# Gated cross-attention with feed-forward: which engine makes the low parts of the output weights

## The chip, the cores and the metric

The kernel runs on one core of a Trainium2 chip. The metric is device time in microseconds (us) of one launch, the median of several executions. Beside it stands one profiled execution, from whose trace all single durations come. Engines: TensorE (PE; PEld is its weight load), VectorE (DVE), ScalarE (ACT), GpSimd (POOL), SyncE (SP, which issues all loads and stores here).

## The reference

Eight sequences of 128 rows and 512 columns, float32. Attention has 32 query heads in 8 groups, each group with one key and value head, head size 128.

```
q = rope(layernorm(x) @ wq);  k = rope(ctx @ wk);  v = ctx @ wv
w = softmax(mask(q k^T / sqrt(128)))
x = x + tanh(g_x) * (concat(w v) @ wo)
x = x + tanh(g_f) * ((silu(h Wg^T) * (h Wu^T)) @ Wd^T),   h = layernorm(x)
```

## The kernel before, in words

A float32 product is made of three faster ones. Every operand is split into a high part, rounded to the matmul type fp32r (ScalarE, an activation Copy), and a low part, the exact rest (a subtraction, `whole - high`, also written as fp32r). `product` then adds high x high, high x low and low x high (lines 305 to 307).

The attention runs in 8 passes (`g`, one per group), each over 8 units (`b`, one sequence each); unit number u = 8 g + b. Every engine has its own program, an order written out by hand, and they meet only in semaphores. In unit u TensorE does, in this order: `project_out(u-1)` (12 matmuls, 4 heads, weights `wo_hi` and `wo_lo` of the pass of u-1), `weigh_values(u)`, `spread_probs(u+1)`, `scores(u+3)`, in odd passes `project_v` for the pair of passes that follows, and `project_rope` of one query block of the next pass; in units 0 and 4 of a pass also of a key block. Passes 0, 2, 4 and 6 are called even here. Pass 7 has no `project_rope`. After the attention comes the feed-forward part, 22 steps of gate, up and down products, which the change does not touch.

The other engines' share of unit u, in order:

- ScalarE: in unit 0 of a pass the four high parts `wo_hi` (each once the last product that reads the old one is done: `wo_done` of `project_out(u-1)`, head by head), then `take_outputs(u)` (`ot_hi`), `take_probs(u+1)` (`pt_hi`), the four exponentials of u+3 (they wait for `row_max(u+3)`), two copies that swap the halves of a rotary block (`swap`, lines 577 and 578), and high parts of later weights.
- VectorE: `add_out(u-1)` (writes `acc`, line 795), `split_outputs(u)` (`ot_lo`), `split_probs(u+1)` (`pt_lo`), in odd passes `split_v`, `row_max(u+3)` (lines 775 and 778), `rope_cos` (`rope_c`, line 755), `invert_sums(u+3)`, `rope_sin` (`rope_s`, line 759); in units 0 and 4 a second rotary pair. `rope_cos` waits for `swap` and for the rotation before it on GpSimd. All low parts have line 702, as one helper records them.
- GpSimd: in unit 0 of a pass four subtractions for `wo_lo` (line 920), then `normalise(u+3)` (`prob`, line 953, once `invert_sums(u+3)` is done), the rotations `k_rot` and `q_rot` (line 948), and the low parts of later weights (`wq_lo`, `wk_lo`, `wv_lo`, line 920). So when a pass begins, GpSimd may still have `prob`, `q_rot` and `wq_lo` of the unit before to do.

TensorE needs `ot_lo(u)` and `add_out(u-1)` for `project_out(u)`, the first thing in unit u+1; and the `rope_cos` of a rotary block for the block after next, since there are two PSUM banks for them.

Weights come in blocks of 128 x 512 through a ring of 8 buffers (`raw`). SyncE loads block n once the low part of block n - 8 is done. VectorE makes the low parts of the first 3 blocks (semaphore `w_lo_dve_ok`), GpSimd those of all others (`w_lo_ok`).

Of the kernel before, what the change touches and what calls it, by code (L numbers as in the profile page):

```python
# [15 lines left out]
RING = 8  # L16


def gated_cross_attention_block(
# [16 lines left out]
    G = wk.shape[0]  # L36
    HPG = wo.shape[1]
# [14 lines left out]
    def rope_units(g, b):  # L52

        if g + 1 == G:
            return []
        half, h = b // HALF, b % HALF
        units = [(g + 1, half, 0)] if h == 0 else []
        return units + [(g + 1, half, 1 + h)]

    def late_weights(g, b):  # L60

        if b == 0 and g + 1 < G:
            return [("q", g + 1, 3)]
        if b in (1, 2) and g % 2 == 0 and g // 2 + 1 < PAIRS:
            return [("v", g // 2 + 1, b - 1)]
        if b >= 5 and g + 2 < G:
            return ([("k", g + 2, 0)] if b == 5 else []) + [("q", g + 2, b - 5)]
        if 1 <= b <= 5 and g == G - 1:
            return [[("gate", 0, 0), ("up", 0, 0), ("gate", 1, 0), ("up", 1, 0), ("down", 0, 0)][b - 1]]
        return []  # L70

    def step_weights(t):
        blocks = [("down", t + 1, 0)] if t + 1 < STEPS else []
        return blocks + ([("gate", t + 2, 0), ("up", t + 2, 0)] if t + 2 < STEPS else [])


    blocks = [("v", 0, 0), ("v", 0, 1), ("k", 0, 0)] + [("q", 0, h) for h in range(HPG)]
# [6 lines left out]
        blocks += step_weights(t)  # L84
    block_no = {blk: n for n, blk in enumerate(blocks)}
    assert len(block_no) == len(blocks)
    DVE_BLOCKS = 3

    with ExitStack() as ctx:
        def sb(name, shape, dt=F32):  # L90
# [2 lines left out]
        def sem(name):  # L93
            return ctx.enter_context(nc.semaphore(name))
# [73 lines left out]
        w_hi_ok, w_lo_ok, w_lo_dve_ok = sem("w_hi_ok"), sem("w_lo_ok"), sem("w_lo_dve_ok")  # L168
# [28 lines left out]
        def c_raw(b):  # L197
            return q_rot[:, b // HALF, b % HALF, :]
# [17 lines left out]
        def weight(blk, hi):  # L216
# [10 lines left out]
            at = ("gate", "up", "down").index(kind) * DM  # L227
            return (fw_hi if hi else fw_lo)[n % 2][:, at:at + DM]

        block = ctx.enter_context(nc.Block())  # L230

        @block.sync
        def _(sp):
            def load_c(b):
                sp.dma_start(c_raw(b), ctx_t[b].rearrange("p k r -> p (k r)")).then_inc(c_in[b], 16)

            def load_x(b):
                sp.dma_start(acc[:, b, :], x[b]).then_inc(x_in[b], 16)

            def load_w(blk):  # L240
                n = block_no[blk]
                kind, i, m = blk
                if n >= RING:
                    if n - RING < DVE_BLOCKS:
                        sp.wait_ge(w_lo_dve_ok, n - RING + 1)
                    else:
                        sp.wait_ge(w_lo_ok, n - RING - DVE_BLOCKS + 1)
                if kind == "q":
                    of = wq[i, m]
                elif kind == "k":  # L250
                    of = wk[i]
                elif kind == "v":
                    of = wv[i, m]
                elif kind == "o":
                    of = wo[i, m]
                else:
                    of = w_ffn[i % FC, ("gate", "up", "down").index(kind)]
                sp.dma_start(raw[:, n % RING, :], of).then_inc(w_in[n % RING], 16)

            def store(b):  # L260
                sp.wait_ge(y_ok, b + 1)
                sp.dma_start(out[b], acc[:, b, :]).then_inc(out_stored, 16)

            sp.dma_start(idn[:, :], ident).then_inc(ident_in, 16)
            load_c(0)
            load_w(("v", 0, 0))
            load_w(("v", 0, 1))
            for b in range(1, HALF):
                load_c(b)
            load_w(("k", 0, 0))  # L270
            for b in range(HALF):
                load_x(b)
            for b in range(HALF, B):
                load_c(b)
            sp.dma_start(tables[:, :, :], rope.rearrange("n p r -> p n r")).then_inc(tables_in, 16)
            for h in range(HPG):
                load_w(("q", 0, h))
            for b in range(HALF, B):
                load_x(b)
            sp.dma_start(bound[:, :, :], mask).then_inc(mask_in, 16)  # L280
            sp.dma_start(gate_in[:, :], gates).then_inc(gates_in, 16)
            load_w(("k", 1, 0))
            for h in range(3):
                load_w(("q", 1, h))
            for g in range(G):
                for h in range(HPG):
                    load_w(("o", g, h))
                for b in range(B):
                    for blk in late_weights(g, b):
                        load_w(blk)  # L290
            for t in range(STEPS):
                for blk in step_weights(t):
                    load_w(blk)
                if t == FC + 1:
                    for b in range(HALF):
                        store(b)
            for b in range(HALF, B):
                store(b)
            sp.wait_ge(out_stored, 16 * B)

        @block.tensor
        def _(pe):
# [4 lines left out]
                return pe.matmul(out_ps, ll, rh, start=False, stop=last)  # L307

            def weights_ready(blk):
                n = block_no[blk]  # L310
                if n < DVE_BLOCKS:
                    pe.wait_ge(w_lo_dve_ok, n + 1)
                else:
                    pe.wait_ge(w_lo_ok, n - DVE_BLOCKS + 1)

            def context_ready(b):
                if b in C_DVE:
# [382 lines left out]
        def _(dve):  # L700
# [61 lines left out]
            def rotate(unit):  # L762
                rope_cos(unit)
                rope_sin(unit)
# [19 lines left out]
            def split_probs(u):  # L784
                dve.wait_ge(pt_hi_ok, u + 1)
                sub(pt_lo[:, :], ps_pt[:, :], pt_hi[:, :]).then_inc(pt_lo_ok, 1)

            def split_outputs(u):
                dve.wait_ge(ot_hi_ok, u + 1)
                sub(ot_lo[:, :], ps_o[:, :], ot_hi[:, :]).then_inc(ot_lo_ok, 1)  # L790
# [73 lines left out]
            for g in range(G):  # L864
                for b in range(B):
                    u = g * B + b
                    units = rope_units(g, b)
                    if u == 0:
                        rotate(units[0])
                        split_outputs(0)  # L870
                        split_probs(1)
                        row_max(3)
                        rope_cos(units[1])
                        invert_sums(3)
                        rope_sin(units[1])
                        continue
                    add_out(u - 1)
                    split_outputs(u)
                    if u + 1 < UNITS:
                        split_probs(u + 1)  # L880
                    if g % 2 == 1 and g // 2 + 1 < PAIRS:
                        split_v(g // 2 + 1, b)
                    if u + 3 < UNITS:
                        row_max(u + 3)
                    if units:
                        rope_cos(units[0])
                    if g == G - 1 and b >= 1:
                        ln_last(b - 1)
                    if u + 3 < UNITS:
                        invert_sums(u + 3)  # L890
                    if units:
                        rope_sin(units[0])
                    for unit in units[1:]:
                        rotate(unit)
                    if g == G - 1 and b >= 3:
                        last_xn(b - 3)
# [3 lines left out]
            for t in range(STEPS):  # L900
# [9 lines left out]
                if t % FC == FC - 1:  # L910
                    for r in range(HALF):
                        b = t // FC * HALF + r
# [5 lines left out]
        def _(pool):  # L918
# [7 lines left out]
            def split_w(blk):  # L926
                n = block_no[blk]
                pool.wait_ge(w_hi_ok, n + 1)
                sub(weight(blk, False), raw[:, n % RING, :], weight(blk, True)).then_inc(w_lo_ok, 1)
# [53 lines left out]
            for g in range(G):  # L983
                for b in range(B):
                    u = g * B + b
                    if b == 0:
                        for h in range(HPG):
                            split_w(("o", g, h))
                    units = rope_units(g, b)
                    if u == 0:  # L990
                        rotate(units[0])
                        units = units[1:]
                    if u + 3 < UNITS:
                        normalise(u + 3)
                    for unit in units:
                        rotate(unit)
                    for blk in late_weights(g, b):
                        split_w(blk)
                    if g == G - 1 and b >= 1:
                        ln_last(b - 1)  # L1000
# [64 lines left out]
```

## Time and profile before

| | |
|---|---|
| median of 3 runs | 796.03 us (795.22 to 797.96) |
| profiled execution | 797.04 us, its span 795.2 us |
| busy in the span | PE 97%, DVE 52%, ACT 50%, POOL 51% |
| passes | begin near 68 (pass 0) and 564 us (pass 7); feed-forward from about 600 us |

The span is what the trace covers; 1.84 us of the execution lie around it. A busy PE is not PE at its peak, since matmuls overlap in the records: those of 128x512 are shown with about 0.39 us each and start 0.23 us apart.

### The profile page before, as it was taken

To read this page: it belongs to the slowest core of one execution; us is meant where nothing else is said; L and a number is where in the kernel's file an instruction comes from. 1 tells how busy PE (TensorE), PEld (TensorE's weight loads), DVE (VectorE), ACT (ScalarE), POOL (GpSimd) and SP (SyncE) were. 2 spreads that over 40 slices of the span, in tenths; PEclk is the share of its full clock that TensorE was granted. 3 is DMA by queue.
4 is the path that set the end of the run, shared out by engine and by line. 5 is a ranking of instruction groups with operands and counts; after the bars stand their busy time and mean duration, and the time that the engine had idled before them with its cause. 6 is when DMAs were issued, how large, how long until landed. Compare 5 with 4: busy or idle time off the path is not lost.

```text
span 795.2 us, 11003 instructions
## 1 busy us (share of the span) xinstructions
PE 770.6 (97%) x3944; PEld 651.7 (82%) x3944; DVE 413.3 (52%) x701; ACT 394.0 (50%) x1050; POOL 407.8 (51%) x315
## 2 busy tenths in 40 slices
PE   7897999999999999999999999999798999999998
PEld 7785888888888888888888888888677888888886
DVE  6955656555456556555565555565576322232223
ACT  5655556545654664555556546545454433324231
POOL 4556536624555474257457234733577554645551
PEclk9997999999999999999999999999899999999999
DMA  9412101200120120012002001200110233352301
GB/s 317 136 41 67 31 10 40 80 1 10 59 66 14 40 80 1 1 41 80 28 27 80 14 1 40 80 1 1 53 41 27 80 101 98 93 159 85 111 30 53
DMA packets 25492, 46.12 MB, mean 58 GB/s; under 512 B 2912, under 2 KB 3552, under 8 KB 25440
## 3 DMA queue, kind: packets, MB, share of 16 engines
q1 hardware_dynamic: 25440, 45.43, 19.1%
q8 instruction: 32, 0.52, 0.3%
q14 instruction: 20, 0.16, 0.1%
HBM read 43.32 MB, written 2.10 MB: 57 GB/s over the span
## 4 chain that ended last, share of the span: by engine, by line
PE 66%; DVE 16%; ACT 8%; POOL 6%; issue 3%; DMA 1%; SPq 0%; ACTq 0%; DVEq 0%; POOLq 0%
PE bank L305 20%; PE bank L307 20%; PE bank L306 20%; PE bank L384 4%; ACT prob L589 4%; POOL wo_lo L920 3%; DVE rope_c L755 3%; PE bank L393 2%; DVE nmax L778 2%; DVE rope_s L759 2%; DVE bank L775 2%; DVE ot_lo L702 2%; ACT swap L578 2%; POOL q_rot L948 2%; DVE pt_lo L702 1%
## 5 line engine op out<-in xcount | busy, mean ns | idle before, releaser
L953 POOL TENSOR_TENSOR prob<-prob,rinv 128x512 f32<-128x512 f32 x64 | 87.2, 1363 | 244.1 <-DVE rinv L782 243.9
L589 ACT ACTIVATE prob<-bank,nmax 128x128 f32<-128x128 f32 x256 | 90.5, 366 | 163.8 <-DVE nmax L778 163.8
L755 DVE TENSOR_TENSOR rope_c<-bank,tables 128x512 f32<-128x512 f32 x80 | 55.3, 691 | 200.0 <-ACT swap L578 164.2
L920 POOL TENSOR_TENSOR c_lo<-raw,c_hi 128x512 fp32r<-128x512 f32 x66 | 92.2, 1420 | 78.9 <-ACT c_hi L559 78.9
L305 PE MATMUL bank<-wo_hi,ot_hi 128*128 128x512 f32 x256 | 103.2, 403 | 11.4 <-DVE ot_lo L702 6.6
L305 PE MATMUL bank<-xn_hi,wq_hi 128*128 128x512 f32 x256 | 103.3, 404 | 0.0
L307 PE MATMUL bank<-wo_hi,ot_lo 128*128 128x512 f32 x256 | 101.7, 397 | 0.0
L306 PE MATMUL bank<-wo_lo,ot_hi 128*128 128x512 f32 x256 | 101.7, 397 | 0.0
L306 PE MATMUL bank<-xn_lo,wq_hi 128*128 128x512 f32 x256 | 100.5, 393 | 0.0
L307 PE MATMUL bank<-xn_hi,wq_lo 128*128 128x512 f32 x256 | 100.5, 392 | 0.0
L948 POOL TENSOR_TENSOR q_rot<-rope_c,rope_s 128x512 f32<-128x512 f32 x64 | 82.9, 1295 | 30.8 <-DVE rope_s L759 30.8
L559 ACT ACTIVATE c_hi<-raw 128x512 fp32r<-128x512 f32 x66 | 39.2, 623 | 95.1 <-PE bank L307 95.1
L305 PEld LDWEIGHTS bank<-wo_hi,ot_hi 128*128 128x128 f32 x256 | 49.0, 191 | 25.1 <-DVE ot_lo L702 9.0
L305 PE MATMUL bank<-xn_hi,c_hi 128*128 128x512 f32 x176 | 68.8, 391 | 0.0
L307 PE MATMUL bank<-xn_hi,c_lo 128*128 128x512 f32 x176 | 68.5, 389 | 0.0
L306 PE MATMUL bank<-xn_lo,c_hi 128*128 128x512 f32 x176 | 68.5, 389 | 0.0
L384 PE MATMUL bank<-k_rot,q_rot 128*128 128x128 f32 x512 | 67.3, 275 | 0.0
L577 ACT ACTIVATE swap<-bank 64x512 f32<-64x512 f32 x80 | 47.6, 595 | 32.4 <-DVE rope_s L759 24.0
L384 PEld LDWEIGHTS bank<-k_rot,q_rot 128*128 128x128 f32 x512 | 62.1, 192 | 0.1
L307 PEld LDWEIGHTS bank<-wo_hi,ot_lo 128*128 128x128 f32 x256 | 49.2, 192 | 10.6
L306 PEld LDWEIGHTS bank<-wo_lo,ot_hi 128*128 128x128 f32 x256 | 49.3, 192 | 9.6
L307 PEld LDWEIGHTS bank<-xn_hi,wq_lo 128*128 128x128 f32 x256 | 48.4, 189 | 10.7
(95 smaller groups left out, 1673.8 us busy)
## 6 DMA issues: line engine op xcount, KB each, us to landing
raw<-in_w_ffn SPq DMA_DIRECT2D x66, 256.0 KB, 2.6
raw<-in_wq SPq DMA_DIRECT2D x32, 256.0 KB, 2.7
raw<-in_wo SPq DMA_DIRECT2D x32, 256.0 KB, 2.7
q_rot<-in_ctx_t SPq DMA_DIRECT2D x8, 256.0 KB, 5.6
raw<-in_wv SPq DMA_DIRECT2D x8, 256.0 KB, 2.7
raw<-in_wk SPq DMA_DIRECT2D x8, 256.0 KB, 2.8
acc<-in_x SPq DMA_DIRECT2D x8, 256.0 KB, 6.8
out<-acc SPq DMA_DIRECT2D x8, 256.0 KB, 2.1
```

The lines of the kernel that those rows point to most:

```text
L305: pe.matmul(out_ps, lh, rh, start=first, stop=False)
L306: pe.matmul(out_ps, lh, rl, start=False, stop=False)
L307: return pe.matmul(out_ps, ll, rh, start=False, stop=last)
L384: mm = pe.matmul(ps_s[u % 2][:, h * P:(h + 1) * P], q_rot[:, half, h, r], k_rot[:, half, r], start=True, stop=True)
L559: act.activation(weight(blk, True), raw[:, n % RING, :], ACT.Copy).then_inc(w_hi_ok, 1)
L577: act.activation(swap[0:P // 2, :], ps[P // 2:P, :], ACT.Copy)
L589: e = act.activation(prob[:, u % 2, h, :], ps_s[u % 2][:, h * P:(h + 1) * P], ACT.Exp, bias=nmax[:, u % 2, h:h + 1], scale=-1.0, accum_out ...
L702: return dve.tensor_tensor(out_lo, whole, f32(hi), ALU.subtract)
L755: dve.tensor_tensor(heads(rope_c[:, :]), heads(ps_rope[n % 2][:, :]), over_heads(cos_k if unit[2] == 0 else cos_q), ALU.mult).then_inc(cos ...
L920: return pool.tensor_tensor(out_lo, whole, f32(hi), ALU.subtract)
L948: pool.tensor_tensor(rotated(unit), rope_c[:, :], rope_s[:, :], ALU.add).then_inc(rot_ok, 1)
L953: pool.tensor_tensor(p4, p4, rinv[:, u % 2, :].unsqueeze(2).broadcast_to([P, HPG, P]), ALU.mult).then_inc(prob_ok, 1)
```

## The change

The four low parts `wo_lo` of a pass are subtracted by VectorE instead of GpSimd, ahead of all else that VectorE does in unit 0 of that pass, `add_out(u-1)` included. Whoever waits for the low part of a weight block (TensorE for its products, SyncE for the ring buffer) now asks `weight_split` which of the two semaphores counts the block and how far. Which loads there are and their order stay as they were.

```diff
-    DVE_BLOCKS = 3
+    dve_blocks = [("v", 0, 0), ("v", 0, 1), ("k", 0, 0)] + [("o", g, h) for g in range(G) for h in range(HPG)]
+    pool_blocks = [blk for blk in blocks if blk not in dve_blocks]
...
+        def weight_split(blk):
+
+            if blk in dve_blocks:
+                return w_lo_dve_ok, dve_blocks.index(blk) + 1
+            return w_lo_ok, pool_blocks.index(blk) + 1
...
         # SyncE, load_w
                 if n >= RING:
-                    if n - RING < DVE_BLOCKS:
-                        sp.wait_ge(w_lo_dve_ok, n - RING + 1)
-                    else:
-                        sp.wait_ge(w_lo_ok, n - RING - DVE_BLOCKS + 1)
+                    sp.wait_ge(*weight_split(blocks[n - RING]))
...
             def weights_ready(blk):
-                n = block_no[blk]
-                if n < DVE_BLOCKS:
-                    pe.wait_ge(w_lo_dve_ok, n + 1)
-                else:
-                    pe.wait_ge(w_lo_ok, n - DVE_BLOCKS + 1)
+                pe.wait_ge(*weight_split(blk))
...
         # VectorE, the loop over passes and units
                 for b in range(B):
                     u = g * B + b
                     units = rope_units(g, b)
+                    if b == 0:
+                        for h in range(HPG):
+                            split_w(("o", g, h))
                     if u == 0:
...
         # GpSimd, the loop over passes and units
                     u = g * B + b
-                    if b == 0:
-                        for h in range(HPG):
-                            split_w(("o", g, h))
                     units = rope_units(g, b)
```

## Rows read from the trace of the kernel before

**Rows 1.** The page's part 4, the chain by line.

```profile
PE bank L305 20%; PE bank L307 20%; PE bank L306 20%; PE bank L384 4%; ACT prob L589 4%; POOL wo_lo L920 3%; DVE rope_c L755 3%; PE bank L393 2%; DVE nmax L778 2%; DVE rope_s L759 2%; DVE bank L775 2%; DVE ot_lo L702 2%; ACT swap L578 2%; POOL q_rot L948 2%; DVE pt_lo L702 1%
```

**Rows 2.** Waits of TensorE's matmuls: total us, times, longest us.

```profile
PE bank L305 <- POOL wo_lo L920: 4.5, 3, 4.1
```

**Rows 3.** Timeline, kernel start: start us, us, engine, line, operation, tiles, count, [idle, releaser].

```profile
7.38 0.69 DVE L702 TENSOR_TENSOR wv_lo<-raw,wv_hi 128x512 fp32r<-128x512 f32 x1 [1.28 <-ACT wv_hi L559]
8.16 2.99 POOL L920 TENSOR_TENSOR c_lo<-q_rot,c_hi 128x512 fp32r<-128x512 f32 x2 [7.33 <-ACT c_hi L533]
...
8.69 1.30 DVE L702 TENSOR_TENSOR c_lo<-q_rot,c_hi 128x512 fp32r<-128x512 f32 x1 [0.62 <-ACT c_hi L533]
...
10.04 1.66 DVE L702 TENSOR_TENSOR wk_lo<-raw,wk_hi 128x512 fp32r<-128x512 f32 x1
```

**Rows 4.** Timeline, start of pass 2, GpSimd.

```profile
211.06 1.40 POOL L953 TENSOR_TENSOR prob<-prob,rinv 128x512 f32<-128x512 f32 x1 [5.01 <-DVE rinv L782]
212.42 1.30 POOL L948 TENSOR_TENSOR q_rot<-rope_c,rope_s 128x512 f32<-128x512 f32 x1
...
214.93 5.03 POOL L920 TENSOR_TENSOR wo_lo<-raw,wo_hi 128x512 fp32r<-128x512 f32 x4
```

**Rows 5.** Timeline, start of pass 2, ScalarE, VectorE and TensorE.

```profile
210.74 2.18 ACT L559 ACTIVATE wo_hi<-raw 128x512 fp32r<-128x512 f32 x4
...
211.48 0.75 DVE L795 SCALAR_TENSOR_TENSOR acc<-bank,gate_tanh,acc 128x512 f32<-128x512 f32 x1
...
214.63 0.69 DVE L775 TENSOR_TENSOR bank<-bank,bound 128x512 f32<-128x512 f32 x1
...
218.85 0.69 DVE L755 TENSOR_TENSOR rope_c<-bank,tables 128x512 f32<-128x512 f32 x1 [2.80 <-ACT swap L578]
...
222.74 0.69 DVE L755 TENSOR_TENSOR rope_c<-bank,tables 128x512 f32<-128x512 f32 x1 [2.23 <-POOL k_rot L948]
...
224.60 0.68 DVE L702 TENSOR_TENSOR ot_lo<-bank,ot_hi 128x512 fp32r<-128x512 f32 x1
...
231.94 0.68 DVE L702 TENSOR_TENSOR ot_lo<-bank,ot_hi 128x512 fp32r<-128x512 f32 x1
...
225.56 0.39 PE L305 MATMUL bank<-wo_hi,ot_hi 128*128 128x512 f32 x1
...
233.07 0.39 PE L305 MATMUL bank<-wo_hi,ot_hi 128*128 128x512 f32 x1
```

**Rows 6.** Timeline, second unit of passes 1 and 3, VectorE and TensorE.

```profile
148.03 0.68 DVE L702 TENSOR_TENSOR ot_lo<-bank,ot_hi 128x512 fp32r<-128x512 f32 x1
...
151.63 0.39 PE L305 MATMUL bank<-wo_hi,ot_hi 128*128 128x512 f32 x1
...
291.96 0.68 DVE L702 TENSOR_TENSOR ot_lo<-bank,ot_hi 128x512 fp32r<-128x512 f32 x1
...
294.35 0.39 PE L305 MATMUL bank<-wo_hi,ot_hi 128*128 128x512 f32 x1
```

**Rows 7.** Timeline, start of pass 7.

```profile
564.27 0.74 DVE L795 SCALAR_TENSOR_TENSOR acc<-bank,gate_tanh,acc 128x512 f32<-128x512 f32 x1
...
567.85 0.77 PE L305 MATMUL bank<-wo_hi,ot_hi 128*128 128x512 f32 x1 [4.14 <-POOL wo_lo L920]
```

**Rows 8.** Timeline 64 to 74; then windows: us, TensorE busy (instructions), PEclk, DMA share, GB/s.

```profile
64.12 0.50 PE L305 MATMUL bank<-pt_hi,v_hi 128*128 128x512 f32 x1 [2.01 <-DVE pt_lo L702]
...
70.87 1.64 DVE L759 TENSOR_TENSOR rope_s<-swap,tables 128x512 f32<-128x512 f32 x1
72.43 0.68 DVE L702 TENSOR_TENSOR ot_lo<-bank,ot_hi 128x512 fp32r<-128x512 f32 x1
...
73.16 0.80 PE L305 MATMUL bank<-wo_hi,ot_hi 128*128 128x512 f32 x1 [3.30 <-DVE ot_lo L702]
...
65.20:68.30 3.10, 3.10 (x10) 0.50 0.00 0
...
73.10:78.60 5.50, 5.44 (x13) 0.50 0.32 96
```

## The prediction

> **What bounds the kernel now.** I read the chain that ended last first [rows 1]: three TensorE lines hold 20% each, and the rest is small shares of VectorE, ScalarE and GpSimd, among them 3% for the very instruction that moves. So TensorE bounds most of the span, but there are stretches where the chain leaves it. The waits come next [rows 2]: the matmuls waited only 4.5 us in all for `wo_lo`, 4.1 of them once. That is nearly all that an earlier `wo_lo` can give back. The question is then what the other engines pay, so I read the timeline of one pass start in an even pass, engine by engine [rows 4, 5], the same place in odd passes [rows 6] and in the last pass [rows 7], and TensorE's clock where it had waited [rows 8].
>
> What is to be seen there: in a unit VectorE goes around a ring with the others: `row_max`, then ScalarE's exponentials and `swap`, then `rope_c`, `rope_s`, `acc`, `ot_lo`, `pt_lo`, and `row_max` again. Its order is fixed, so what delays `row_max` delays everything behind it. Two `ot_lo` stand 231.94 - 224.60 = 7.34 us apart, TensorE's units 233.07 - 225.56 = 7.51 us [rows 5]. In even passes the ring is thus almost as long as TensorE's work, and makes up 0.17 us a unit. From the start of an `ot_lo` to the matmul that waited for it 0.73 us pass (72.43 to 73.16) [rows 8]; for the one at 224.60 the result is there at 225.33 and TensorE takes it at 225.56, so VectorE is 0.23 us ahead. In odd passes TensorE also projects the values: the same two instructions leave 294.35 - 291.96 - 0.73 = 1.66 us in pass 3, and 151.63 - 148.03 - 0.73 = 2.87 us in pass 1 [rows 6].
>
> **What the change costs and gives, step by step.**
>
> *Removed.* Four GpSimd subtractions a pass, 5.03 us in a row [rows 4]. Behind them `normalise` and the `k` rotation stood waiting. But `normalise(u+3)` also waits for ScalarE's exponentials, and these for `row_max`: in pass 2 the two releases fall together (row_max's `rope_c` at 218.85, GpSimd free near 219.9). I credit 0.3 us, out of `rope_c` to `rope_c` 3.89 us [rows 5], for the end of that queue. No DMA is added; the ring slots come free when the split is done, within some us of the old time, and a load is far shorter than the pass, so that costs nothing.
>
> *Added.* Four subtractions on VectorE, each with both inputs in SBUF. Alone such a one takes 0.69 us [rows 3], and the next can start 0.08 before its end, as `ot_lo` at 72.43 does before the `rope_s` that began at 70.87 and took 1.64 is over [rows 8]: 0.60 a piece. Beside GpSimd it does not: at the start of the kernel `c_lo` took 1.30 and `wk_lo` 1.66 us on VectorE while GpSimd did two of its own, which took 2.99 together [rows 3]. The order fits exact alternation: GpSimd 8.16 to 9.43, VectorE to 9.99, GpSimd to 11.15, VectorE to 11.70. So the two engines wait each other out, with some 0.57 us for a VectorE turn and 1.16 for a GpSimd turn. The Trainium skill, "SBUF — State Buffer", section "Who interferes with whom", states this rule: a VectorE instruction with two SBUF inputs and a GpSimd one that reads SBUF exclude each other for a whole instruction. The trace agrees with its 1.66 against 0.69; by the rule and by the row the sum is the same, and it speaks against this change. Against it stands "GPSIMD Engine Reference", which has VectorE as the place for such two-input work at about half the time: true of 0.69 against a quarter of 5.03, and by it alone the change would be the first rival below.
>
> Is GpSimd busy when VectorE arrives? Yes. VectorE comes to the place at 211.48, where `acc` now starts [rows 5]. ScalarE's first `wo_hi` is ready at about 211.4, the others follow every 0.54, so they do not hold it. GpSimd has `prob` (since 211.06), `q_rot` and then `wq_lo` (between the end of `q_rot`, 213.72, and the `wo_lo` at 214.93) to do one after another [rows 4]. Turns: `prob` to 212.46, subtraction to 213.03, `q_rot` to 214.19, subtraction to 214.76, `wq_lo` to 215.92, subtraction to 216.49, last one alone to about 217.1. That is 5.6 us for four.
>
> *Moved.* `acc` starts at 217.1 instead of 211.48. VectorE had 1.2 us of idle time before `ot_lo`, so of 5.6 us the ring feels less: 217.1 + 0.66 + 0.60 + 0.60 puts `row_max` at 218.95 instead of 214.63, 4.3 us late. The shift goes through the exponentials and both swaps (all wait for `row_max` in ScalarE's order); less the 0.3 from above, the second `rope_c` and the `ot_lo` behind it come 4.0 us late in an even pass. TensorE has 0.23 us for it: it stands about 3.8 us more, in three pieces (project_out at once 0.4, the rotary product behind `cos_ok` 0.7, the next project_out the rest, about 2.7). The ring cannot make this up at 0.17 us a unit.
>
> *The clock.* After a wait of 2.01 us before 64.12 the granted clock was at its lower level (0.50) from 65.2 to 68.3, after 3.30 us before 73.16 from 73.1 to 78.6 [rows 8]. That cost about half of 3.1 and of 5.5 us. The wait of 2.7 us lies between these, so I add 2.0 us to TensorE in each even pass (0 and 2.7 are the ends).
>
> Odd passes 3 and 5: no rotation queue is shortened, shift 4.3 us. TensorE entered from an even pass and is 2.0 later by the clock while the ring is not (2.0 less the 0.23 of cover used up, 1.77), so the cover is 1.66 + 1.77 = 3.4 us, and 0.9 us is left. Without the clock step the cover is 1.66, and 2.7 us are left. Pass 1 has 2.87 of cover: 1.5 us. In odd passes the ring catches up behind TensorE's longer units, so nothing is carried on.
>
> Pass 0: `rope_s` at 70.87 took 1.64 us because it waited out a GpSimd subtraction, and TensorE waited for the `ot_lo` behind it [rows 8]. Now the subtractions are done in VectorE's own idle time while ScalarE works. I take -0.6 us. Pass 7: now TensorE waited 4.14 us for `wo_lo` and then kept GpSimd's pace [rows 7]. After: VectorE comes at 564.27, two GpSimd instructions are in its way, the four end at about 568.8, `acc` and `ot_lo` put the matmul at 570.1 to 570.2, and the 12 products then run at the lower clock (13 instructions in 5.5 us [rows 8], 0.43 each, to 575.3), where before they ran at GpSimd's pace of 5.03 / 4 a head (567.85 + 3 x 1.26 + 3 x 0.43 = 572.9). That is +2.3, an estimate, less 1.77 for the ring being ahead out of pass 6: +0.6.
>
> **Sum.** Pass 0 -0.6; pass 1 +1.5; passes 2, 4, 6 3 x 5.8 = +17.4; passes 3, 5 2 x 0.9 = +1.8; pass 7 +0.6. Together +20.7 us. Without clock steps in the even passes: -0.6 + 1.5 + 3 x 4.0 + 2 x 2.7 + 2.3 = +20.6; so the clock hardly matters for the sum. The profiled execution took 797.04 us, 1.84 more than its span of 795.2, and 1.0 over the median of 796.03. 797.04 + 20.7 = 817.7; beside the median, 816.7. I say 817. This case's own range, with a shift of 3.0 to 5.3 us in each pass start from 1 to 6, is 809 to 825.
>
> **Rivals.**
>
> *The subtractions go through at their own pace* (VectorE keeps the port from one to the next, GpSimd waits). Then four take 2.4 us, `row_max` comes 1.1 us late, the rotation gives 0.3 back: +0.8 in even passes, nothing in odd ones, where the rest of the waits for `wo_lo`, 4.5 - 4.1 = 0.4 us, vanishes [rows 2]. -0.6 + 2.4 - 0.4 = +1.4, so 797: no change. For it: 0.69 alone. Against: the alternation at 8.16 to 11.70, where VectorE's next subtraction did not get in ahead of GpSimd's. Chance 0.13.
>
> *Faster.* Besides that pace, TensorE starts pass 7 at 568 with its full clock: its 12 products, 0.23 apart, end at 570.8 instead of 572.9, -2.1; and the even passes' 0.8 is covered, for the queue behind `wo_lo` was worth more than 0.3. -0.6 - 0.4 - 2.1 = -3.1: 793. It decides if `row_max` is under 0.3 us late. Against: VectorE has only 1.2 us free there and four turns at 0.60 are 2.4. Chance 0.05.
>
> *Dearer.* The clock falls in the odd passes as well and the ring is not ahead after the even ones (it waits for TensorE somewhere I count as free): 3 x 6.7 + 2 x 4.2 + 1.5 + 2.3 - 0.6 = +31: 827. Chance 0.12.
>
> **Numbers.** Forecast case 0.70, free pace 0.13, dearer 0.12, faster 0.05. The range 802 to 828 leaves out the two light cases. A difference under 0.3% (2.4 us) cannot be told from none here: faster 0.05, same 0.12, slower 0.83.
>
> **What will show it.** The profile after: `wo_lo` on VectorE with a mean of 1.2 to 1.6 us, not 0.69 (wrong if near 0.7); `row_max` 4 us later after the start of each pass; TensorE waiting for `ot_lo` rather than for `wo_lo`, 2 to 3 us at the start of the third unit of passes 2, 4 and 6, under 2 us in odd passes; a granted clock of 0.5 for some us behind those waits; the feed-forward part unchanged. The prediction is wrong if GpSimd's `prob`, `q_rot` and `wq_lo` shift behind the subtractions instead of between them, or if VectorE makes up the delay before TensorE needs it.

## The result, and the profile after

| | before | after |
|---|---|---|
| median | 797.0 us (795.22 to 798.83, 4 runs) | 816.87 us (816.05 to 818.38, 4 runs) |
| ratio | | 1.0251 (95%: 1.0221 to 1.0282) |
| profiled execution, span | 797.04, 795.2 us | 817.15, 815.4 us |

2.5% slower: the interval of the ratio lies wholly above 1.02. Executions of one kernel differ in how often TensorE's granted clock falls (its mean over the span was 0.987 to 0.994 in the 21 executions of the kernel before beside run 1), so 1 to 2 us between two single traces can be chance, and the medians decide. First the page of the kernel after: the line of engines and the chain by line. They answer to [rows 1].

```profile
PE 777.8 (95%) x3944; PEld 655.3 (80%) x3944; DVE 449.3 (55%) x733; ACT 395.0 (48%) x1050; POOL 373.5 (46%) x283
...
PE bank L309 21%; PE bank L311 21%; PE bank L310 21%; DVE wo_lo L702 5%; PE bank L384 5%; ACT prob L589 3%; DVE rope_c L755 2%; PE bank L393 2%; DVE rope_s L759 2%; DVE ot_lo L702 2%; DVE nmax L778 1%; DVE acc L795 1%; DVE bank L775 1%; ACT swap L578 1%; POOL k_rot L951 1%
```

TensorE's share of busy time fell from 97% to 95%, and in the chain `wo_lo` has grown from 3% (GpSimd) to 5% (VectorE). Then the waits (total us, times, longest us), which answer to [rows 2]:

```profile
PE bank L305 <- DVE ot_lo L702: 6.6, 4, 3.3
...
POOL prob L956 <- DVE rinv L782: 293.1, 64, 8.3
...
PE bank L309 <- DVE ot_lo L702: 24.7, 15, 6.3
```

The first line is of the kernel before, the other two are of the kernel after. No wait of TensorE for `wo_lo` is left, so that much of the change did what it says: 4.5 us. TensorE now waits 24.7 us in 15 waits for `ot_lo`; before it was 6.6 us in 4 waits. And the instructions that moved, by tile (min, median and max in ns):

```profile
L702 DVE TENSOR_TENSOR wo_lo<-raw,wo_hi x32: 676/1532/1790, 67.5 to 585.2; 128x512 fp32r<-128x512 f32 x32
```

The median is 1.53 us and the mean 1.33 us (1.2 to 1.6 was forecast), where one subtraction by itself takes 0.69 [rows 3]. Now the start of pass 2 in the timeline. First GpSimd; the rows answer to [rows 4].

```profile
211.11 1.40 POOL L956 TENSOR_TENSOR prob<-prob,rinv 128x512 f32<-128x512 f32 x1 [4.99 <-DVE rinv L782]
212.47 1.75 POOL L951 TENSOR_TENSOR q_rot<-rope_c,rope_s 128x512 f32<-128x512 f32 x1
214.18 1.73 POOL L923 TENSOR_TENSOR wq_lo<-raw,wq_hi 128x512 fp32r<-128x512 f32 x1
```

`prob` is as long as before; `q_rot` took 1.75 us and `wq_lo` 1.73, where before they took 1.30 and 1.29. Each is longer by about 0.45 us, in which a subtraction of VectorE runs. Then VectorE, and TensorE's three waits there, which answer to [rows 5]:

```profile
211.52 5.54 DVE L702 TENSOR_TENSOR wo_lo<-raw,wo_hi 128x512 fp32r<-128x512 f32 x4
216.98 0.74 DVE L795 SCALAR_TENSOR_TENSOR acc<-bank,gate_tanh,acc 128x512 f32<-128x512 f32 x1
...
218.84 0.69 DVE L775 TENSOR_TENSOR bank<-bank,bound 128x512 f32<-128x512 f32 x1
...
223.05 0.69 DVE L755 TENSOR_TENSOR rope_c<-bank,tables 128x512 f32<-128x512 f32 x1 [2.80 <-ACT swap L578]
...
226.66 0.69 DVE L755 TENSOR_TENSOR rope_c<-bank,tables 128x512 f32<-128x512 f32 x1 [2.25 <-POOL k_rot L951]
...
228.52 0.68 DVE L702 TENSOR_TENSOR ot_lo<-bank,ot_hi 128x512 fp32r<-128x512 f32 x1
```

```profile
218.37 0.50 PE L309 MATMUL bank<-wo_hi,ot_hi 128*128 128x512 f32 x1 [0.16 <-DVE ot_lo L702]
...
223.80 0.50 PE L309 MATMUL bank<-xn_hi,wq_hi 128*128 128x512 f32 x1 [0.38 <-DVE rope_c L755]
...
229.26 0.69 PE L309 MATMUL bank<-wo_hi,ot_hi 128*128 128x512 f32 x1 [2.45 <-DVE ot_lo L702]
```

Four subtractions take 5.54 us: one after another they are recorded with 1.53, 1.79, 1.77 and 0.68 us, so three of them wait out a GpSimd instruction and the last, behind the end of `wq_lo`, does not. `acc` goes from 211.48 to 216.98, `row_max` (line 775) from 214.63 to 218.84, the first `rope_c` from 218.85 to 223.05, the second from 222.74 to 226.66, `ot_lo` of the second unit from 224.60 to 228.52: 4.2 us late at `row_max`, 3.9 at `ot_lo`. TensorE waits 0.16, 0.38 and 2.45 us, and takes that `ot_lo` 3.7 us later (229.26 for 225.56). The clock behind these waits (us, TensorE's busy time and instructions, PEclk, DMA share, GB/s), for [rows 8], in passes 2, 4 and 6 and in the last pass; the matmul is the one that waited in pass 6:

```profile
229.30:232.50 3.20, 3.20 (x8) 0.52 0.22 66
...
380.00:383.00 3.00, 3.00 (x8) 0.50 0.38 87
...
527.93 0.50 PE L309 MATMUL bank<-wo_hi,ot_hi 128*128 128x512 f32 x1 [2.45 <-DVE ot_lo L702]
...
528.00:532.00 4.00, 4.00 (x20) 1.00 0.25 66
618.20:621.60 3.40, 3.40 (x11) 0.55 0.24 69
```

Behind the 2.45 us of pass 2 it stood at its lower level (0.52 in this stretch) for about 3 us, and likewise in pass 4. Behind the same 2.45 us in pass 6 it stayed at 1.00. It fell once more at 618, behind a wait of 1.88 us that is there before as well, without a fall. Last, pass 7, for [rows 7]:

```profile
581.44 4.40 DVE L702 TENSOR_TENSOR wo_lo<-raw,wo_hi 128x512 fp32r<-128x512 f32 x4
...
587.16 0.79 PE L309 MATMUL bank<-wo_hi,ot_hi 128*128 128x512 f32 x1 [6.28 <-DVE ot_lo L702]
```

Two GpSimd instructions were in the way, so the four took 4.40 us; TensorE waited 6.28 us for `ot_lo` where it had waited 4.14 for `wo_lo`.

Where the 20.1 us between the two profiled executions came from, read from the times at which the scores that TensorE computes in a pass's first unit start in the two timelines:

| stretch | before, us | after, us | change | predicted |
|---|---|---|---|---|
| start to pass 1 | 134.94 | 133.24 | -1.7 | -0.6 |
| pass 1 | 76.69 | 78.42 | +1.7 | +1.5 |
| pass 2 | 65.53 | 70.86 | +5.3 | +5.8 |
| pass 3 | 77.19 | 78.48 | +1.3 | +0.9 |
| pass 4 | 65.59 | 70.88 | +5.3 | +5.8 |
| pass 5 | 77.15 | 78.46 | +1.3 | +0.9 |
| pass 6 | 65.56 | 69.48 | +3.9 | +5.8 |
| pass 7, to the scores in its fifth unit | 27.45 | 28.73 | +1.3 | +0.6 |
| the rest | 205.1 | 206.8 | +1.7 | 0 |

### The profile page after: what moved, and what is told of

The parts are those of the page before. It is cut to its first block, busy times and chain, and to the rows that moved or that the text cites. A ratio compares the mean times of both kernels' runs of the same rounds, so it can differ in the third digit from the quotient of the medians.

```text
span 815.4 us, 11003 instructions
## 1 busy us (share of the span) xinstructions
PE 777.8 (95%) x3944; PEld 655.3 (80%) x3944; DVE 449.3 (55%) x733; ACT 395.0 (48%) x1050; POOL 373.5 (46%) x283
## 4 chain that ended last, share of the span: by engine, by line
PE 70%; DVE 18%; ACT 6%; issue 3%; POOL 2%; DMA 1%; SPq 1%; DVEq 0%; ACTq 0%; POOLq 0%
PE bank L309 21%; PE bank L311 21%; PE bank L310 21%; DVE wo_lo L702 5%; PE bank L384 5%; ACT prob L589 3%; DVE rope_c L755 2%; PE bank L393 2%; DVE rope_s L759 2%; DVE ot_lo L702 2%; DVE nmax L778 1%; DVE acc L795 1%; DVE bank L775 1%; ACT swap L578 1%; POOL k_rot L951 1%
## 5 line engine op out<-in xcount | busy, mean ns | idle before, releaser
L309 PE MATMUL bank<-wo_hi,ot_hi 128*128 128x512 f32 x256 | 105.0, 410 | 24.7 <-DVE ot_lo L702 24.7
L951 POOL TENSOR_TENSOR q_rot<-rope_c,rope_s 128x512 f32<-128x512 f32 x64 | 86.0, 1344 | 30.8 <-DVE rope_s L759 30.8
L309 PEld LDWEIGHTS bank<-xn_hi,wq_hi 128*128 128x128 f32 x256 | 48.6, 190 | 10.5 <-DVE rope_c L755 1.7
```

The lines of the kernel that those rows point to most:

```text
L309: pe.matmul(out_ps, lh, rh, start=first, stop=False)
L951: pool.tensor_tensor(rotated(unit), rope_c[:, :], rope_s[:, :], ALU.add).then_inc(rot_ok, 1)
```

## The experiments

Ratios are to the kernel before, run beside each. Edits are against the changed kernel unless it says otherwise.

**1. GpSimd held back.** Is it the taking of turns? GpSimd waits until the four are done before it starts the last unit's `prob` of a pass.

```diff
         # GpSimd, the loop over passes and units
+                    if b == B - 1 and g + 1 < G:
+                        pool.wait_ge(*weight_split(("o", g + 1, HPG - 1)))
                     if u + 3 < UNITS:
                         normalise(u + 3)
```

> Theory (the shared access to SBUF): each of the four VectorE subtractions waits out a GpSimd instruction, that is 5.5 us for four where 2.4 would do. Held back until they are over, GpSimd takes no turn between them: wo_lo has a median near 0.69 us, row_max comes 1.1 us late in place of 4.3, and the sum is that of the first rival, +1.4 us, minus what the last pass gives: 797 to 800 us, ratio to before 1.000 to 1.005. Rival (it is the place: four instructions ahead of acc cost what they cost, whoever else works): 1.02 or more, since GpSimd is now held as well.

Measured: 797.4 us, ratio 0.9987 (0.9973 to 1.0000). From the tile's list and the timeline of this kernel at pass 2:

```profile
L702 DVE TENSOR_TENSOR wo_lo<-raw,wo_hi x32: 679/686/1328, 67.8 to 566.5; 128x512 fp32r<-128x512 f32 x32
...
210.08 2.49 DVE L702 TENSOR_TENSOR wo_lo<-raw,wo_hi 128x512 fp32r<-128x512 f32 x4
...
214.34 0.69 DVE L775 TENSOR_TENSOR bank<-bank,bound 128x512 f32<-128x512 f32 x1
...
212.65 1.04 POOL L956 TENSOR_TENSOR prob<-prob,rinv 128x512 f32<-128x512 f32 x1 [8.00 <-DVE wo_lo L702]
213.65 1.29 POOL L951 TENSOR_TENSOR q_rot<-rope_c,rope_s 128x512 f32<-128x512 f32 x1
```

The same four instructions at the same place take 2.49 us instead of 5.54, and GpSimd's `q_rot` takes 1.29 instead of 1.75. (`prob` takes 1.04 instead of 1.40, but it took 1.40 in the kernel before as well: there it began while VectorE's `rope_s` ran, which also has both inputs in SBUF.) All of the 20 us is gone, although GpSimd's `prob` now begins 2.6 us after VectorE's first subtraction, where it began 0.4 us ahead of it. `row_max` comes at 214.34 when the scores of the pass start at 210.22, 4.12 us later; before it was 3.00 (214.63 less 211.63), after 7.18 (218.84 less 211.66). So it is 1.1 us late, as expected, and pass 2 takes 66.42 us, 0.9 over before. The place costs 0.9 us in an even pass; the rest, with the fall of the clock that it brought, is due to the turns with GpSimd. The time lies within the expected 797 to 800 us, the ratio a little below the expected 1.000 to 1.005. In the trace the start of the kernel is 1.4 us shorter (scores of pass 1 at 133.52, against 134.94), odd passes are 0.3 to 0.4 us shorter, and pass 7 is 1.0 us shorter to its fifth unit; the rest is 1.7 us longer, by a fall of the clock at 599 us.

**2. Two on each.** Is the cost in proportion to the number?

```diff
-    dve_blocks = [...] + [("o", g, h) for g in range(G) for h in range(HPG)]
+    dve_blocks = [...] + [("o", g, h) for g in range(G) for h in range(2)]
...
         # VectorE: for h in range(2);  GpSimd, first in unit 0: for h in range(2, HPG)
```

> Two low parts of wo a pass on VectorE first thing, two on GpSimd as before. Theory (turns, and cover that must be used up first): VectorE is through with its two 3.3 us after it comes, row_max is 2.0 us late. Even passes +1.7, odd +0.3, pass 7 +1.2, pass 0 about 0: +7 us, ratio 1.007 to 1.011, no fall of the clock in passes 2 to 6. Rival (each of them costs the same): half of the change's 20 us, ratio 1.012 or more.

Measured: 804.0 us, ratio 1.0069 (1.0045 to 1.0092). By tile and by TensorE's one wait at the third unit of pass 2:

```profile
L702 DVE TENSOR_TENSOR wo_lo<-raw,wo_hi x16: 1326/1642/1789, 68.5 to 570.8; 128x512 fp32r<-128x512 f32 x16
L923 POOL TENSOR_TENSOR wo_lo<-raw,wo_hi x16: 1276/1292/1718, 69.5 to 573.6; 128x512 fp32r<-128x512 f32 x16
...
226.40 0.50 PE L309 MATMUL bank<-wo_hi,ot_hi 128*128 128x512 f32 x1 [1.27 <-DVE ot_lo L702]
```

Little over a quarter of the cost for half the number: VectorE's median is 1.64 us, so each costs no less, but the cover (the time by which VectorE's result is ready ahead of TensorE's need) is used up first. The passes took +1.6 (pass 2), +0.4 (pass 3) against before, and no fall of the clock showed from pass 1 to 6.

**3. Behind row_max.** Is it VectorE or the place on it?

```diff
         # VectorE, the loop over passes and units
-                    if b == 0:
+                    if u == 0:
                         for h in range(HPG):
                             split_w(("o", g, h))
...
                     if u + 3 < UNITS:
                         row_max(u + 3)
+                    if b == 0:
+                        for h in range(HPG):
+                            split_w(("o", g, h))
                     if units:
                         rope_cos(units[0])
```

> VectorE makes all low parts of wo, but in passes 1 to 7 behind row_max, where it waited 2.8 us for the swap. Theory: GpSimd is through with its queue there, each takes 0.6 us, four fit into the 2.8 us, row_max is not late and nothing in the ring shifts. Pass 0 keeps its gain of 1.7 us, the small waits for wo_lo in passes 3 and 5 go (-0.8), in pass 7 the first part is ready 1.1 us later than GpSimd's (+1.2): about -1.5, 794 to 797 us, ratio 0.996 to 1.000. Rival (VectorE has no room for four more instructions a pass, ring or not): +2.4 us in each of 7 passes, ratio 1.015 or more.

Measured: 795.2 us, ratio 0.9961 (0.9945 to 0.9976): a little faster than before, clear of the spread but a small step. The timeline at pass 2, and TensorE in pass 7:

```profile
211.05 0.69 DVE L775 TENSOR_TENSOR bank<-bank,bound 128x512 f32<-128x512 f32 x1
...
212.38 2.49 DVE L702 TENSOR_TENSOR wo_lo<-raw,wo_hi 128x512 fp32r<-128x512 f32 x4
215.27 0.69 DVE L755 TENSOR_TENSOR rope_c<-bank,tables 128x512 f32<-128x512 f32 x1 [0.40 <-ACT swap L578]
...
563.99 0.76 PE L309 MATMUL bank<-wo_hi,ot_hi 128*128 128x512 f32 x1 [5.28 <-DVE wo_lo L702]
```

The four take 2.49 us, and `rope_c` behind them still waits 0.40 us for the swap where it waited 2.80: they lie wholly in idle time. Pass 2 takes 65.41 us and pass 3 76.70 (before 65.53 and 77.19), which makes 1.4 us over passes 2 to 6. In pass 7 TensorE now waits 5.28 us for `wo_lo` (4.14 before): the first one is ready only behind `row_max`, and there are no rotary products to fill the time. This trace is the fastest of the kernel's ten executions, and 3.6 us of its gain lie before pass 1 (scores at 131.34); run 4 has the same program up to pass 7, and there they came at 136.08. So the trace shows that nothing is lost in passes 1 to 6, and the gain of the whole rests on the medians.

**4. The same, but in pass 7 before row_max.** Can pass 7 be spared the later `wo_lo`? The edit is against run 3.

```diff
         # VectorE
                     if u + 1 < UNITS:
                         split_probs(u + 1)
+                    if b == 0 and g == G - 1:
+                        for h in range(HPG):
+                            split_w(("o", g, h))
...
                         row_max(u + 3)
-                    if b == 0:
+                    if b == 0 and g < G - 1:
```

> As the run with the low parts behind row_max, but in pass 7 they stand right behind pt_lo, before row_max. Theory: the first is ready at about 567.5, like GpSimd's, and TensorE then isn't held to GpSimd's pace: pass 7 costs 1.2 us less than there, about -3 us in all, 792 to 795 us, ratio 0.994 to 0.998. Rival (row_max 2.4 us late in pass 7 costs TensorE the same later): no better than the other one.

Measured: 794.15 us, ratio 0.9940 (0.9917 to 0.9963). This interval and the last one's overlap, so the pass has to tell. TensorE in pass 7:

```profile
567.40 0.68 PE L309 MATMUL bank<-wo_hi,ot_hi 128*128 128x512 f32 x1 [3.94 <-DVE wo_lo L702]
```

From the scores of pass 7's first unit to those of the second it is 10.55 us, against 12.70 in run 3, 11.88 before and 13.19 after. The place is not all of it: behind this wait the clock was back at 1.00 from 571 us, some 3.5 us after the wait had ended, while in run 3 it stayed at 0.50 for 5 us.

**5. The clock held up in the changed kernel.** What does the clock step cost?

```diff
         # TensorE, start of a unit
+                    if b == 2 and g >= 2 and g % 2 == 0:
+                        pe.wait_ge(v_lo_ok, (g // 2 + 1) * B)
+                        for _ in range(10):
+                            pe.matmul(bank[2][:, 0:P], idn[:, :], idn[:, :], start=True, stop=True)
                     project_out(u - 1)
```

> The changed kernel with 10 small matmuls into an unused PSUM bank at the start of the third unit of passes 2, 4 and 6, where TensorE waits 2.45 us for ot_lo; the output is the same. Theory (the prediction's, that the clock step hardly matters for the sum): the clock stays at 1.00 behind these waits, passes 2 and 4 get 1.5 us shorter each, but the ring is then no longer ahead when passes 3 and 5 begin, and these get about 1.4 us longer each; pass 6 had no fall anyway. 0 to -1 us against the changed kernel, ratio to before 1.021 to 1.026. Rival (the clock steps are a cost of their own): -3 us, ratio 1.019 to 1.021 and passes 3 and 5 unchanged.

Measured: 818.5 us, ratio 1.0275 (1.0255 to 1.0294). That is above what either of the two expected; from the changed kernel's 1.0251 (1.0221 to 1.0282) the intervals show no difference. TensorE in pass 2, then in pass 3, and the clock behind both:

```profile
227.14 2.39 PE L505 MATMUL bank<-idn 128*128 128x128 f32 x20
229.75 0.50 PE L309 MATMUL bank<-wo_hi,ot_hi 128*128 128x512 f32 x1 [0.22 <-DVE ot_lo L706]
...
301.29 0.50 PE L309 MATMUL bank<-wo_hi,ot_hi 128*128 128x512 f32 x1 [2.01 <-DVE ot_lo L706]
...
229.70:233.00 3.30, 3.25 (x14) 1.00 0.25 60
302.00:305.00 3.00, 3.00 (x9) 0.50 0.31 87
```

The even passes got shorter, as both expected: pass 2 takes 69.41 us for 70.86. But pass 3 takes 81.44 for 78.48, 3.0 us more where the theory had 1.4 and the rival nothing. The ring is no longer ahead (TensorE waits 2.01 us for 1.50, and 0.55 before it), and behind this longer wait the clock fell there, for some 3 us; in pass 5 it was the same. To hold the clock in one place moved its fall to the next, and in the trace that costs more than it saves (1.4 us less in each of passes 2 and 4, 3.0 more in each of 3 and 5).

**6. Behind row_max, with filled waits.** Run 4 with such small matmuls in four waits: 8 ahead of `weigh_values(0)`, 10, 13 and 7 at the start of units 1, 57 and 62.

```diff
         # TensorE, start of a unit (the other two alike: u == 1 with 10, u == UNITS - 2 with 7)
+                    if u == UNITS - B + 1:
+                        pe.wait_ge(v_lo_ok, PAIRS * B)
+                        for _ in range(13):
+                            pe.matmul(bank[2][:, 0:P], idn[:, :], idn[:, :], start=True, stop=True)
```

> As the run with the low parts behind row_max except in pass 7, and small matmuls into an unused bank in four waits of TensorE (8 and 10 at the start of pass 0, 13 in pass 7, 7 in the last but one unit). Theory: the clock doesn't fall behind these waits; in pass 7 TensorE then does its 12 products in 2.7 us rather than 4.3 (it can't go faster than VectorE's four), -1.5 us, and 1 to 2 us more at pass 0 and at the end where the clock fell: 2 to 5 us less than that run, 789 to 792 us, ratio 0.989 to 0.993. Rival (the small matmuls come in the way of the real ones, or others bound these places): no gain, 0.994 or more.

Measured: 791.6 us, ratio 0.9927 (0.9911 to 0.9943). In pass 7 of this kernel:

```profile
565.50 0.47 PE L309 MATMUL bank<-wo_hi,ot_hi 128*128 128x512 f32 x1 [0.95 <-DVE wo_lo L717]
```

From the scores that TensorE computes in unit 56 to those in unit 57 it is 8.85 us (run 4: 10.55); by unit 60 the lead has shrunk from 1.7 to 0.8 us (25.33 and 26.09). A fall at 73 us was still seen in the profiled execution, none in pass 7 or later.

**7 and 8. Which part of that is the clock's?** The same filling in the kernel before (GpSimd makes the low parts), and run 6 once more beside it.

> The kernel before (GpSimd makes the low parts) with the same small matmuls in the same four waits. If the gain of the filled run is one of the clock alone, this one is as fast, ratio 0.990 to 0.994. Theory: in pass 7 TensorE is held to GpSimd's 1.26 us a head whatever its clock, so there is no gain; only pass 0 and the end win, up to 4 and 1.6 us: 792 to 795 us, ratio 0.994 to 0.998. The same filled kernel with the low parts behind row_max is run beside it.

> The filled kernel with the low parts behind row_max again, for comparison on the same chip: 0.990 to 0.994, and 1.5 to 4 us less than the kernel before with the same filling, by pass 7 (-2.5) and the two small waits for wo_lo (-0.8).

Measured: 794.4 us, ratio 0.9966 (0.9954 to 0.9979), and 790.1 us, ratio 0.9911 (0.9896 to 0.9926). TensorE in pass 7 of the kernel before with filling:

```profile
566.80 0.47 PE L305 MATMUL bank<-wo_hi,ot_hi 128*128 128x512 f32 x1 [1.30 <-POOL wo_lo L935]
...
567.95 0.50 PE L305 MATMUL bank<-wo_hi,ot_hi 128*128 128x512 f32 x1 [0.22 <-POOL wo_lo L935]
...
569.19 0.50 PE L305 MATMUL bank<-wo_hi,ot_hi 128*128 128x512 f32 x1 [0.28 <-POOL wo_lo L935]
...
570.43 0.50 PE L305 MATMUL bank<-wo_hi,ot_hi 128*128 128x512 f32 x1 [0.28 <-POOL wo_lo L935]
```

The heads start 1.15 to 1.24 us apart, at GpSimd's pace, as expected. But "no gain" in pass 7 was wrong: from the scores in unit 56 to those in unit 57 it is 10.82 us, where it was 11.88 before without filling, and to unit 60 1.1 us less too. The end, where up to 1.6 us was expected, gave nothing in these two traces, as the kernel before had no fall there. In run 8 the same stretch of pass 7 takes 8.89 us, and by unit 60 run 8 is 1.0 us ahead of run 7, not the 2.5 expected; passes 2 to 6 give it 1.5 us, and the start another 1.7, where the trace of run 7 has a fall of the clock at 73 us and that of run 8 none. The medians are 4.3 us apart, just above the expected 1.5 to 4. The executions whose mean clock was 1.00 took 793.5 and 794.3 us in run 7 and 789.8 to 790.7 in run 8, so the difference is not the clock's. The filling thus gives 0.3%, and the low parts on VectorE at the right place 0.5% on top. This version (0.9911) is faster than both kernels.

## Why the prediction was right, and where its terms were off

The whole was right: 817 predicted, 816.87 measured, by the mechanism that was forecast. That it fits within 1 us is partly luck, as the terms show:

- *Turns at SBUF.* Forecast from two rows at the start of the kernel: four in 5.6 us, with GpSimd's three between them. Measured 5.54, and GpSimd's `q_rot` and `wq_lo` ended at 214.22 and 215.91, forecast for 214.19 and 215.92. Run 1 shows it by taking GpSimd away: 2.49 us and no loss. The first rival (free pace, +1.4 us) is what run 1 made true.
- *The shift.* `row_max` 4.3 us late forecast, 4.2 measured; `ot_lo` of the second unit 4.0 and 3.9; TensorE's waits 0.4, 0.7 and 2.7 forecast, 0.16, 0.38 and 2.45 shown as idle time (the records of matmuls run on a little, so these are the smaller; the matmul itself came 3.7 us late, 3.8 forecast).
- *Even passes.* 3.8 + 2.0 forecast, 5.3 measured in passes 2 and 4 and 3.9 in pass 6, where the clock did not fall. So the shift was sized rightly, and the 2.0 for the clock was too much: the fall took 1.4 us in two passes (70.86 less 69.48; run 5 gives the same, 70.86 less 69.41) and nothing in pass 6, where the term missed by 1.9 us.
- *Odd passes.* The cover of 3.4 us behind an even pass with a clock step left 0.9; 1.3 was measured. A smaller clock step leaves a smaller cover, which is the way it was off. Run 5 shows the cover at work: with the clock held in pass 2, pass 3 pays. The statement that the clock hardly matters for the sum was not borne out by run 5. Of the 3.0 us that pass 3 lost there, 1.1 us show as longer waits of TensorE, which is the trade that was forecast in the main; the rest goes with a fall of the clock in pass 3, which the prediction had only in its "dearer" rival. The median came out no lower than the changed kernel's.
- *Pass 0.* -0.6 forecast, -1.7 measured. TensorE's wait there went from 3.30 to 2.62 us, which is the forecast term. The rest goes with the clock, which came back near 76 us, before the change near 79. That is chance of the single execution as far as the runs tell: runs 3 and 4, with the same program up to there, reach pass 1 at 131.34 and 136.08 us.
- *Pass 7.* +0.6 forecast, +1.3 measured. The forecast took off 1.77 us for a ring ahead by the clock step in pass 6, and that step did not come; without it, its own sum gives +2.3, which is 1.0 too much, and no run shows why.
- *The end.* Nothing was forecast, 1.7 us measured, a clock fall at 618 us behind an old wait. It is not bound to the change: the traces of runs 1, 2, 4 and 5 show a fall behind that wait, those of run 3 and the kernel before none. The terms that were off, -1.9, -1.1, some tenths each in the other passes, and +1.7 here, nearly cancel; the sum is better than its parts.
- *Credit for GpSimd.* 0.3 us forecast for the shorter queue; `rope_c` to `rope_c` went from 3.89 to 3.61 us.
- *A slip in a sum.* The terms of the "dearer" rival add up to +31.7 us, not +31; it bears on nothing else.

What stays open: why the same wait of 2.45 us brought the clock down in two passes and not in the third. No run here separates that.

## What to carry to other kernels

Before work is moved to VectorE, look whether both its inputs are in SBUF and what GpSimd has queued at that moment: the price here was 5.54 us beside a busy GpSimd and 2.49 us beside an idle one for the same four instructions. Then ask what the moved work stands in front of: ahead of `acc` it delayed a ring that TensorE was waiting on, while behind `row_max` it filled 2.8 us that VectorE spent waiting anyway. "First thing" is the right place only for what is needed first, and here TensorE needed `ot_lo` of the next unit before it needed earlier weights.

## What the runs showed of the hardware

- When VectorE has a row of instructions with both inputs in SBUF and GpSimd has a queue too, the two take turns, one instruction each: 1.53, 1.79, 1.77 us for a VectorE subtraction that takes 0.69 alone. GpSimd pays too: its `q_rot` went from 1.30 to 1.75 us.
- A VectorE instruction with one input in PSUM was not held up: in run 1 `ot_lo` began in the middle of GpSimd's `prob` (212.65 to 213.69) and took 0.68 us.

```profile
213.15 0.68 DVE L702 TENSOR_TENSOR ot_lo<-bank,ot_hi 128x512 fp32r<-128x512 f32 x1
```

- The Trainium skill, "SBUF — State Buffer", section "Who interferes with whom", has a VectorE instruction with two SBUF inputs contend with a GpSimd one that reads SBUF, and calls what they share an exclusive lock. The traces agree: 1.53 us median for 0.69, with the GpSimd instruction waited out whole, and 0.68 for the `ot_lo` above, which has one SBUF input.
- The granted clock after a wait is not set by that wait's length alone. The wait of 2.45 us came three times: the clock was at its lower level for some us behind two of them and at 1.00 behind the third. Waits of 1.9 to 2.0 us went both ways too, and a wait of 2.60 us at 72 us in run 3 had no fall. A forecast should carry such steps (1.4 us each here, or nothing) as a range.
